# Four edits to a one-core GNN, attention and mixture-of-experts kernel: rolled expert loop, fewer early edge steps, loads and places in another order

## The chip, the cores and the metric

The kernel runs on one core of a Trainium2 chip. The metric is the device time of that core in microseconds. The engines are named PE (TensorE matmul; PEld is its weight load), DVE (VectorE), ACT (ScalarE), POOL (GpSimd) and SP (SyncE, which here only issues DMAs). A q behind an engine's name (PEldq, SPq) is its sequencer, which reads the instructions, does the register work and the waits, and hands the rest on.

## The reference

10,000 nodes of width 512, 10,000 edges sorted by target. All of it in fp32:

```
xn = layernorm(x)
conv(x) = mean over incoming edges of x[src] @ W_l.T + x @ W_r.T + b
gnn = conv2(tanh(conv1(xn)))
q, k, v = split(xn @ w_qkv);  phi(t) = elu(t @ proj) + 1, per head (8 heads of 64)
mix = (phi(q) (phi(k).T v)) / (phi(q) . sum phi(k)) @ w_proj + b_proj
x = x + gnn + mix
e = argmax(layernorm(x) @ Wr + br) of 8 experts;  gate = softmax over the one chosen
x = x + gate * (relu(layernorm(x) @ W1[e] + b1[e]) @ W2[e] + b2[e])
```

## The kernel before, in words

Rows are padded to 10,240: 80 tiles of 128 rows (NT), 20 groups of 4 tiles (NG), 10 pairs of groups (PAIRS). Each engine has its own program, written out by hand as steps, and steps of different engines meet only in semaphores. A matmul of fp32 accuracy is three fp32r matmuls of high and low halves. There are five stages.

1. Nodes (to about 1000 us): layernorm, keys, queries, root products, and the first edge sum.
2. Hidden (to about 1500 us): the first convolution's products and tanh.
3. Mix (to 2124 us): step t is one tile. PE makes the 24-matmul product of tile t-8 (L1363), every fourth step the denominators of a group (L1478), a spread matmul (L1489), and the steps of the second edge sum that `edge_steps` gives to t. An edge step is the item `te`: PE sums edge tile te-3 (L441, L442), POOL makes the low half of tile te-2 (L338), gathers tile te (L385) and scatters tile te-4 with an added DMA (L402). Each scatter waits for the landing of the one before it (`e_sc`), four slots of O and G lie between the engines, and PE's sum of edge tile i waits for what those slots hold. The table `mix_edges` says which steps t below 32 do edge work: none below 6, one from 6 on, and a second one in six steps, so that by t = 32 the edges have caught up with t.
4. Route: per group g, SP loads a part (`part_in`, L663) and an aggregate (`agg_in`, L667), DVE adds them and takes the row statistics (`x2`, L1217 to L1222), POOL makes the scale, ACT normalises, PE turns the rows and makes the logits. DVE picks the expert (`best`), PE ranks (L1568 to L1573), DVE makes the places (`places`, from L1240), and POOL scatters the rows into their expert's region. The first four groups are loaded by hand ahead of the loop, around the last steps of the mix.
5. Expert: 87 tiles (XT) of rows of one expert each. In step s, ACT normalises tile s, PE turns tile s-1, makes the first product of tile s-3 (L1619, L1622), turns the hidden row of tile s-5 (L1629) and makes the second product of tile s-7 (L1609, L1611); DVE handles tiles s-2, s-4, s-6 and s-8. PE and DVE need the tile's expert number in a register: `value_load` reads it from the table (a TENSOR_LOAD and two register instructions). In this kernel `next_expert` does that once per step, at the step's end, and both products of the tile use the same register. The 95 steps are written out (`tile_steps`).

Stages 1 to 3 use loops of the hardware (`eng.Fori`) with some steps written out ahead and behind; stages 4 and 5 are written out.

## Time and profile before

| | us |
|---|---|
| median of 3 runs | 2569.31 |
| lowest and highest | 2567.92, 2574.39 |
| the profiled execution | 2567.92 |
| its span in the trace | 2566.1 |
| granted PE clock, mean over the span | 0.974 |

Busy shares of the span: PE 94%, PEld 75%, DVE 69%, POOL 46%, ACT 43%. A busy PE is one whose modelled matmul times cover the span, which is not the same as a PE at its peak: matmuls overlap in the records. Idle time of an engine counts only where another engine waits for it.

### The profile page before, as it was taken

What the parts mean: (1) busy time and instruction counts of PE and PEld (TensorE: products, weight loads), DVE (VectorE), ACT (ScalarE), POOL (GpSimd) and SP (SyncE); (2) the same over time, 40 slices, a digit from 0 to 9 for tenths busy, and PEclk for the clock granted to TensorE, in tenths of its full rate; (3) what the DMA queues carried; (4) which work ended last, traced back from release to release, by engine and by line L of the source; (5) the groups of instructions that cost most, each with busy time, mean ns of one, the idle gap of its engine ahead of it and who ended that gap; (6) DMA issues with size and microseconds to landing.
All of it is one profiled execution on the core that took longest, in us unless ns stands there. A gap on an engine that the chain in (4) does not pass through costs nothing.

```text
span 2566.1 us, 37715 instructions
## 1 busy us (share of the span) xinstructions
PE 2413.8 (94%) x11497; PEld 1928.4 (75%) x11497; DVE 1761.6 (69%) x3695; ACT 1113.5 (43%) x2051; POOL 1193.1 (46%) x1091
## 2 busy tenths in 40 slices
PE   5999999999999998999999978889999997886997
PEld 4788888888888886888888846667777775665886
DVE  5577777777787774434443347777888758976997
ACT  3455545444444442434443423223333324664664
POOL 5676777666666662000000015655556534762333
PEclk8999999999999998999999989999999998997999
DMA  9866757555555545455444447787888778976664
GB/s 371 268 174 185 204 137 196 152 129 139 143 127 144 143 126 158 184 195 197 174 160 191 156 169 206 196 215 225 234 229 235 225 205 340 356 294 205 216 216 153
DMA packets 160241, 511.60 MB, mean 199 GB/s; under 512 B 30338, under 2 KB 30850, under 8 KB 127602
## 3 DMA queue, kind: packets, MB, share of 16 engines
q1 hardware_dynamic: 110916, 381.71, 41.6%
q0 software_dynamic: 49200, 128.35, 22.7%
q8 instruction: 63, 1.03, 0.2%
q14 instruction: 62, 0.51, 0.1%
HBM read 265.93 MB, written 244.06 MB: 199 GB/s over the span
## 4 chain that ended last, share of the span: by engine, by line
PE 83%; DMA 9%; DVE 3%; issue 2%; ACT 2%; SPq 1%; POOL 1%; POOLq 0%; ACTq 0%; DVEq 0%
PE bank L1363 55%; PE bank L1414 8%; DMA agg_d<-O,eidx 5%; PE bank L1370 5%; PE bank L1619 3%; PE bank L1547 2%; PE bank L1478 2%; PE bank L441 1%; PE bank L1622 1%; PE bank L442 1%; DMA r_agg<-agg_d 1%; PE bank L1609 1%; ACT r_xn L968 1%; PE bank L1611 1%; DMA a_x<-in_x 1%
## 5 line engine op out<-in xcount | busy, mean ns | idle before, releaser
L402 POOL DMA_INDIRECT agg_d<-O,eidx x160 | 274.5, 1716 | 226.2 <-DMA agg_d<-O,eidx 174.5
L338 POOL TENSOR_TENSOR G_low<-G,G_high 128x512 fp32r<-128x512 f32 x160 | 239.5, 1497 | 217.7 <-ACT G_high L463 217.6
L385 POOL DMA_INDIRECT G<-y_d,esrc x80 | 87.4, 1093 | 529.2 <-DMA y_d<-b_y 516.7
L421 DVE SCALAR_TENSOR_TENSOR Sj<-erow,dstf,tri 128x128 f32<-128x128 int32 x160 | 187.9, 1175 | 37.4 <-DMA agg_d<-O,eidx 37.4
L463 ACT CAST G_high<-G 128x512 fp32r<-128x512 f32 x160 | 99.2, 620 | 186.1 <-DVE G L1067 167.8
L810 POOL DMA_INDIRECT out<-x_out,x_id x87 | 83.4, 959 | 153.3 <-DVE x_out L1318 150.8
L938 ACT CAST qz_high<-low 128x512 fp32r<-128x512 f32 x80 | 49.7, 621 | 231.6 <-PE bank L1363 155.6
L430 DVE SCALAR_TENSOR_TENSOR eidx<-cnt,todump,dstf 128x1 int32<-128x1 f32 x160 | 142.0, 887 | 7.6
L766 POOL TENSOR_TENSOR pd<-pd,low 128x512 f32<-128x512 f32 (+1 forms) x80 | 142.1, 1776 | 0.0
L338 POOL TENSOR_TENSOR a_xn_rows_low<-a_x,a_xn_rows_high 128x512 fp32r<-128x512 f32 x80 | 141.6, 1770 | 0.3 <-ACT a_xn_rows_high L836 0.3
L338 DVE TENSOR_TENSOR a_phi_low<-low,a_phi_high 128x512 fp32r<-128x512 f32 x80 | 60.0, 750 | 110.3 <-ACT a_phi_high L831 110.3
L1363 PE MATMUL bank<-Wk_high,xnT_high 128*128 128x512 f32 x320 | 128.6, 402 | 6.3 <-DVE xnT_low L338 6.3
L1076 DVE SCALAR_TENSOR_TENSOR low<-bank,low 128x512 f32<-128x512 f32 x80 | 55.3, 691 | 114.2 <-ACT low L854 114.2
L1142 DVE TENSOR_TENSOR low<-bank,r_in 128x512 f32<-128x512 f32 x80 | 55.3, 691 | 113.9 <-PE bank L1363 113.9
L1363 PE MATMUL bank<-xnT_high,W1r_high 128*128 128x512 f32 x320 | 132.3, 413 | 0.0
L1363 PE MATMUL bank<-W2r_high,hT_high 128*128 128x512 f32 x320 | 130.4, 407 | 1.1 <-DVE hT_low L338 1.1
L1363 PE MATMUL bank<-W2r_low,hT_high 128*128 128x512 f32 x320 | 129.3, 404 | 0.0
L1363 PE MATMUL bank<-W2r_high,hT_low 128*128 128x512 f32 x320 | 128.4, 401 | 0.0
L1363 PE MATMUL bank<-Wk_low,xnT_high 128*128 128x512 f32 x320 | 127.9, 400 | 0.0
L1363 PE MATMUL bank<-xnT_high,Wq_high 128*128 128x512 f32 x320 | 124.7, 390 | 2.8 <-DVE xnT_low L338 1.5
L1363 PE MATMUL bank<-Wk_high,xnT_low 128*128 128x512 f32 x320 | 127.2, 398 | 0.0
L1363 PE MATMUL bank<-aggT_high,W1l_high 128*128 128x512 f32 x320 | 125.5, 392 | 1.5 <-DVE aggT_low L338 1.5
(227 smaller groups left out, 7486.0 us busy)
## 6 DMA issues: line engine op xcount, KB each, us to landing
x_rows<-xs_d SPq DMA_DIRECT2D x87, 260.0 KB, 2.8
agg_d<-zero SPq DMA_DIRECT2D x20, 1040.0 KB, 20.1
b_agg<-agg_d SPq DMA_DIRECT2D x20, 1040.0 KB, 8.8
a_x<-in_x SPq DMA_DIRECT2D x20, 1024.0 KB, 6.9
agg_d<-z_halves SPq DMA_DIRECT2D x20, 1024.0 KB, 6.0
q_d<-q_rows SPq DMA_DIRECT2D x80, 256.0 KB, 2.4
r_d<-r_rows SPq DMA_DIRECT2D x80, 256.0 KB, 3.8
r_in<-r_d SPq DMA_DIRECT2D x20, 1024.0 KB, 6.8
```

The lines of the kernel that those rows point to most:

```text
L338: return eng.tensor_tensor(out_, full, high.bitcast(F32), ALU.subtract)
L385: pool.indirect_dma_start(G[:, j, :], None, table, bass.IndirectOffsetOnAxis(ap=esrc[:, b, j:j + 1], axis=0)).then_inc(e_g[j], 16)
L402: pool.indirect_dma_start(agg, bass.IndirectOffsetOnAxis(ap=eidx[:, j, 0:1], axis=0), O[:, j, 0:width], None, compute_op=ALU.add).then_inc ...
L421: dve.scalar_tensor_tensor(Sj[:, :], row, dstf[:, b, j:j + 1], tri[:, :], ALU.is_equal, ALU.mult, accum_out=cnt[:, j:j + 1]).then_inc(e_cn ...
L430: dve.scalar_tensor_tensor(eidx[:, j, :], cnt1[:, j:j + 1], todump[:, b, j:j + 1], dstf[:, b, j:j + 1], ALU.mult, ALU.add).then_inc(e_s, 1)
L463: act.copy(G_high[:, j % 2, :], G[:, j, :]).then_inc(e_gh, 1)
L766: pool.tensor_tensor(acc[0:rows, :], acc[0:rows, :], low[0:rows, k % 4, :], ALU.add).then_inc(a_ks, 1)
L810: pool.indirect_dma_start(out, bass.IndirectOffsetOnAxis(ap=xid[:, i4, 0:1], axis=0), xo[:, i4, :], None).then_inc(x_sc[i4], 16)
L1363: last = pe.matmul(out_, lhs(l, c), rhs(r, c), start=start and c == 0 and i == 0, stop=stop and c == KC - 1 and i == 2)
L1370: last = pe.transpose(psum[:, c * P:(c + 1) * P], row[:, c * P:(c + 1) * P], ident[:, :])
L1414: last = pe.matmul(bank[c][:, :], axr[l][:, 0, k5 % 4, c * P:(c + 1) * P], aph[r][:, k5 % 2, :], start=first and i == 0, stop=final and i ...
L1619: pe.matmul(bank[3 - b][:, :], xT_[0][:, 1 - b, c, :], W1x[:, bass.ds(e * (KC * P) + c * P, D)], start=c == 0, stop=False)
```

## The change

- `edge_steps`: the second edge step stands in three steps (12, 20, 28), not in six (10, 14, ..., 30). At t = 32 the edges are then three steps behind t, and stay so to the end of the mix.
- SP between mix and route: all four `agg_in` come last, behind the four `part_in`, the last two stores of parts, and their landing.
- `route` on DVE: `places()` of group g-3 stands ahead of `x2(0)` of group g.
- Expert stage: `tile_turns` writes out the first 16 steps, rolls four times 16 steps (s = 16 to 79) into a loop of the hardware, and writes out the rest. The expert number is loaded where it is used: on PE twice per step, on DVE once.

```diff
-def tile_steps(body, tail):
-
-    for s in range(XT + tail):
-        body(s)
+def tile_turns(eng, body, tail):
+    for k in range(16):
+        body(0, k)
+    with eng.Fori(1, XT // 16) as it:
+        for k in range(16):
+            body(it, k)
+    for k in range(XT % 16 + tail):
+        body(XT // 16 + k // 16, k % 16)
...
-            now = 0 if t < 6 else 1 + (t in (10, 14, 18, 22, 26, 30))
+            now = 0 if t < 6 else 1 + (t in (12, 20, 28))
...
             part_in(0, 0)
-            sp.wait_ge(e_mm, 2 * NT)
-            part_in(1, 1)
-            sp.wait_ge(e_sc, 16 * 2 * NT)
-            agg_in(0, 0)
             mix(PAIRS, 5)
-            sp.wait_ge(m_p, NT - TG)
-            agg_in(1, 1)
             mix(PAIRS + 1, 1)
             sp.wait_ge(m_p, NT)
-            agg_in(2, 2)
-            agg_in(3, 3)
             part_in(3, 3)
+            sp.wait_ge(e_gl, 2 * NT)
+            sp.wait_ge(m_st[0], 16 * PAIRS)
+            part_in(1, 1)
             sp.wait_ge(m_st[1], 16 * PAIRS)
             part_in(2, 2)
-            sp.wait_ge(m_st[0], 16 * PAIRS)
+            sp.wait_ge(e_sc, 16 * 2 * NT)
+            for k in range(4):
+                agg_in(k, k)
...
-                x2(0)
                 if active(g, 3, NG):
                     places()
+                x2(0)
...
-            def expert(s):
-                b = s % 2
+            def expert(turn, k):
+                s, b = 16 * turn + k, k % 2
                 if active(s, 7, XT):
-                    e = expert_of[s - 7]
+                    turn7, k7 = lagged(turn, k, 7, 16)
+                    e = pe.value_load(tabE[0:1, bass.ds(16 * turn7 + k7, 1)], min_val=0, max_val=EXP - 1)
                     pe.wait_ge(x_rl, s - 6)
...
                 if active(s, 3, XT):
-                    e = expert_of[s - 3]
+                    turn3, k3 = lagged(turn, k, 3, 16)
+                    e = pe.value_load(tabE[0:1, bass.ds(16 * turn3 + k3, 1)], min_val=0, max_val=EXP - 1)
                     pe.wait_ge(x_lo, s - 2)
...
-                next_expert(s - 2)
```

The same is done on the other engines: each `expert(s)` becomes `expert(turn, k)`, DVE loads ahead of its wait for `x_h`, and POOL's wait is the form with `need_apart`.

What stands in a row on PE in the expert stage, before, in one step (from the register load at the end of a step to the first matmul of the first product; x_table is the table of expert numbers, ISA a register instruction):

```order
L1601 TENSOR_LOAD x_table_144
L1601 ISA x2
L1609 REGISTER_ALU [waits x_out,x_relu_low]
L1609 MATMUL bank<-W_twice,x_relu 128x512
L1611 REGISTER_ALU
L1611 MATMUL bank<-W_low_b_102,x_relu 128x512
L1619 ISA [waits x_hidden_bias_and_rows,x_xnT_low]
L1619 MATMUL bank<-W1x,x_xnT_high 128x512
```

And with the change, the same stretch in the rolled loop:

```order
L1600 TENSOR_LOAD x_table_144
L1600 ISA x2
L1603 ISA [waits x_out,x_relu_low]
L1603 MATMUL bank<-W_twice,x_relu 128x512
L1605 REGISTER_ALU
L1605 MATMUL bank<-W_low_b_102,x_relu 128x512
L1610 ISA
L1610 TENSOR_LOAD x_table_144
L1610 ISA x2
L42 REGISTER_ALU [waits x_xnT_low]
L1614 ISA [waits x_hidden_bias_and_rows]
L1614 MATMUL bank<-W1x,x_xnT_high 128x512
```

A second register load stands between the two products, with the register work for its address and for the two waits. Counted without matmuls, and with the instructions that only wait, PE's sequencer has 13 instructions per step before and 297 per turn of 16 steps (18.6 per step) in the loop.

On SP between mix and route, before (r_part, G and r_agg are the targets of the loads, part_d<-m_x is the store of a part):

```order
L663 DMA r_part_103<-part_d 128x2048 [waits mix_qz,mix_stored0]
L663 DMA G<-part_d 128x2048 [waits edge_summed]
L667 DMA r_agg_106<-agg_d 128x2048 [waits edge_scattered]
L629 DMA part_d<-m_x 128x2048 [waits mix_part]
L667 DMA r_agg_107<-agg_d 128x2048 [waits mix_product]
L629 DMA part_d<-m_x 128x2048 [waits mix_part]
L667 DMA r_agg_108<-agg_d 128x2048 [waits mix_product]
L667 DMA r_agg_109<-agg_d 128x2048
L663 DMA r_part_105<-part_d 128x2048
L663 DMA r_part_104<-part_d 128x2048 [waits mix_stored1]
```

And with the change:

```order
L669 DMA r_part_103<-part_d 128x2048 [waits mix_qz,mix_stored0]
L635 DMA part_d<-m_x 128x2048 [waits mix_part] x2
L669 DMA r_part_105<-part_d 128x2048 [waits mix_product]
L669 DMA G<-part_d 128x2048 [waits mix_stored0,edge_sources_low]
L669 DMA r_part_104<-part_d 128x2048 [waits mix_stored1]
L673 DMA r_agg_106<-agg_d 128x2048 [waits edge_scattered]
L673 DMA r_agg_107<-agg_d 128x2048
L673 DMA r_agg_108<-agg_d 128x2048
L673 DMA r_agg_109<-agg_d 128x2048
```

The aggregate of group 0 (r_agg_106), third in this row before, is now the seventh, behind the last store of a part and a wait for its landing.

## Rows read from the trace of the kernel before

**Rows 1.** Stretches: us, length, busy PE, PEld, DVE, ACT, POOL, PE clock, DMA share, GB/s

```profile
1553.40:1734.80 181.40, 156.56 (x591) 113.18 (x590) 135.94 (x254) 53.62 (x97) 103.53 (x77) 0.92 0.78 207
1740.00:1968.00 228.00, 227.94 (x930) 168.36 (x929) 189.40 (x351) 74.80 (x136) 128.85 (x95) 1.00 0.81 230
...
2145.00:2245.00 100.00, 87.39 (x687) 63.24 (x687) 91.67 (x308) 66.75 (x118) 73.27 (x90) 1.00 0.96 358
2350.00:2530.00 180.00, 179.99 (x1100) 154.88 (x1099) 166.65 (x438) 118.06 (x292) 69.99 (x73) 1.00 0.69 217
```

**Rows 2.** Chain of waits, early mix: start us, us, what

```profile
1701.53 0.76 issue
1702.29 6.95 DMA agg_d<-O,eidx
```

**Rows 3.** The scatter's line, 1543 to 1735 us: duration ns min/median/max, starts

```profile
L402 POOL DMA_INDIRECT agg_d<-O,eidx x27: 1583/1586/2086, 1543.6 to 1729.6; - x27
```

**Rows 4.** Timeline of PE: denominators of steps t = 12 and t = 32

```profile
1553.42 3.63 PE L1478 MATMUL bank<-phi_q,KS 128*40 128x512 f32 x8
...
1734.83 3.63 PE L1478 MATMUL bank<-phi_q,KS 128*40 128x512 f32 x8
```

**Rows 5.** Chain of waits, later mix: denominators of t = 44, 48, 52

```profile
1820.30 3.56 PE bank L1478 x8
...
1848.77 3.56 PE bank L1478 x8
...
1877.23 3.56 PE bank L1478 x8
```

**Rows 6.** The mix loop's line, 1844 to 1845 us, PE's sequencer

```profile
L55 PEldq COMPARE_BRANCH  x1: 215/215/215, 1844.6 to 1844.6; - x1
```

**Rows 7.** Chain of waits, from mix to route

```profile
2124.09 0.69 DVE m_x L1169
...
2125.79 0.76 DVE r_rows L1217
...
2132.40 0.23 POOL veps L797
...
2135.78 0.45 PE bank L1370
```

**Rows 8.** Timeline of SP: the last store of a part

```profile
2124.81 0.34 SPq L629 DMA_DIRECT2D part_d<-m_x  x1
```

**Rows 9.** Timeline of DVE: x2(0) of group 2

```profile
2140.08 0.75 DVE L1217 SCALAR_TENSOR_TENSOR r_rows<-r_agg,rd,r_part 128x512 f32<-128x512 f32 x1 [1.15 <-DMA r_part<-part_d]
```

**Rows 10.** Line L667 (agg_in), 2060 to 2150 us

```profile
DMA to landing us min/median/max: 6.8/9.1/13.3
```

**Rows 11.** Timeline of DVE, expert stage: one step to the next

```profile
2441.33 0.22 DVE L1316 SCALAR_TENSOR_TENSOR x_id<-moe_constants,x_rows 128x1 int32<-128x1 f32 x1
...
2443.79 0.22 DVE L1316 SCALAR_TENSOR_TENSOR x_id<-moe_constants,x_rows 128x1 int32<-128x1 f32 x1
```

**Rows 12.** By line, 2441.3 to 2444.0 us: PE's sequencer in one step

```profile
L1609 PEldq ALU_OP  x2: 32/32/32, 2441.3 to 2443.8; - x2
L1619 PEldq FUSED_REGOPS  x4: 46/46/46, 2441.7 to 2442.1; - x4
L1601 PEldq TENSOR_LOAD <-x_table x1: 318/318/318, 2442.5 to 2442.5; - x1
L1601 PEldq FUSED_REGOPS  x1: 151/151/151, 2442.9 to 2442.9; - x1
L1601 PEldq SEQ_ASSERT  x1: 18/18/18, 2443.1 to 2443.1; - x1
L42 PEldq EVENT_SEMAPHORE  x4: 51/51/51, 2441.6 to 2443.2; - x4
```

More of the change, by code:

```diff
@@ L715, in _ @@
             sp.wait_ge(r_tb, TB)
-            def expert(s):
-                need(sp, x_xn, s - 5)
-                row = sp.value_load(tabS[0:1, s:s + 1], min_val=0, max_val=EXP * REG - P)
-                sp.dma_start(xs[:, s % 16, :], xs_d[bass.ds(row, P), :]).then_inc(x_in[s % 8], 16)
-            tile_steps(expert, 0)
+            def expert(turn, k):
+                s = 16 * turn + k
+                if active(s, 0, XT):
+                    need(sp, x_xn, s - 5)
+                    row = sp.value_load(tabS[0:1, bass.ds(s, 1)], min_val=0, max_val=EXP * REG - P)
+                    sp.dma_start(xs[:, k, :], xs_d[bass.ds(row, P), :]).then_inc(x_in[k % 8], 16)
+            tile_turns(sp, expert, 0)
             for k in range(4):
@@ L804, in _, with expert @@
             group_steps(route, 3)
-            def expert(s):
+            def expert(turn, k):
+                s = 16 * turn + k
                 if active(s, 9, XT):
-                    i4 = (s - 9) % 4
-                    pool.wait_ge(x_o, s - 8)
+                    i4 = (k - 9) % 4
+                    need_apart(pool, x_o, s - 8)
                     pool.indirect_dma_start(out, bass.IndirectOffsetOnAxis(ap=xid[:, i4, 0:1], axis=0),
                                             xo[:, i4, :], None).then_inc(x_sc[i4], 16)
-            tile_steps(expert, 9)
+            tile_turns(pool, expert, 9)
         @block.scalar
@@ L995, in _, with expert @@
             group_steps(route, 2)
-            def expert(s):
-                k, b = s % 16, s % 2
+            def expert(turn, k):
+                s, b = 16 * turn + k, k % 2
                 if active(s, 2, XT):
@@ L1012, in expert @@
                                    scale=xs[:, k, D + 1:D + 2]).then_inc(x_xn, 1)
-            tile_steps(expert, 6)
+            tile_turns(act, expert, 6)
         @block.vector
```

34 lines of the change are left out of this document (14 added, 20 removed).

## The prediction, made before the change was run

> **What bounds the kernel now.** I read the busy shares by stretch first. In the early mix PE is busy for 156.56 of 181.4 us and its clock falls to 0.92; in the later mix it is busy for 227.94 of 228; in the route stretch it has 87.39 of 100 and DVE 91.67; in the expert stage PE has 179.99 of 180 and DVE 166.65 [rows 1]. So the later mix is PE-bound, the early mix is not, and in the expert stage two engines are full at once, which has to be looked at more closely.
>
> The chain of waits says what holds the early mix: one scatter's landing after another, with about 0.8 us of POOL's issue between two [rows 2]. The scatter's own line gives the rate: 27 starts from 1543.6 to 1729.6 us, 26 intervals of 7.15 us [rows 3]. Against it stands PE's own pace: in the later mix four steps take 28.47 us (1820.30 to 1848.77, and again to 1877.23), 7.12 per step with one edge step in each [rows 5]. From step 12 to step 32 PE needs 1734.83 - 1553.42 = 181.4 us [rows 4], where 20 steps at 7.12 would be 142.3: it waits for 39 us, because the second edge steps ask for more scatters than land in the time of the products.
>
> Between mix and route, PE ends with the last product at 2124.09. DVE finishes it and has the first sum of the route (x2 of group 0) under way at 2125.79, 1.7 us after PE's end, since that group's loads are in; its four rows take until 2132.40, and PE starts at 2135.78 [rows 7].
>
> In the expert stage DVE's step repeats every 2443.79 - 2441.33 = 2.46 us [rows 11]. PE's sequencer shows how near PE's side is: it starts the step's first register instruction at 2441.3, its last wait is done at 2443.2 + 0.05, and it stands until 2443.8. Less a normal gap of 0.06 that is 0.49 us of slack, so the 13 instructions that are no matmuls take 1.97 us of 2.46 [rows 12]. The gap is what lies between 2442.5 + 0.318 and 2442.9.
>
> **The change, part by part.** Every term is made against the profiled execution of 2567.9 us (span 2566.1), which lies 1.4 below the median of 2569.3.
>
> *Fewer second edge steps: -21.5 us, and +1.5 later.* Until step 32 three edge steps fewer are asked for (one before step 12, two between 12 and 32), so three scatters fewer at 7.15 us. If scatters still set the pace (26 of them from step 9 to 32 make 186 us, PE's own pace for 23 steps 164), that is the gain: 21.5. The other end is PE's pace: 39.1 less two remaining second edge steps of two matmuls, at 227.94 / 930 = 0.245 us per matmul [rows 1], so 38. The lower end is nothing: no scatter less can cost, but the landings (7 us and more) may stretch with what else is moving. I take 21.5, since the chain is scatter after scatter with no PE piece between. The three steps come back at the end of the mix, in steps that had no edge work before: six matmuls, 1.5 us. That the scatters come later there too is hidden: the last edge sum then stands three products ahead of PE's end, some 17 us, and a landing with its issue takes about 8 [rows 2].
>
> *The loads behind the last store: +14.3 us.* Now x2 of group 0 needs an aggregate that is issued only when the last part's store, itself issued 0.7 us after PE's end at 2124.81 [rows 8], has landed. It is the fifth transfer of 1 MB from there: the store, the parts 3, 1 and 2, aggregate 0. The kernel before has the same row with other names, store, aggregates 2 and 3, parts 3 and 2, the last of them also behind the wait for the store, and DVE gets that fifth one at 2140.08, having waited for it [rows 9]: 15.3 us after the store's issue, 16.0 after PE's end. Against 1.7 before, that is +14.3. Bounds by the landing of the aggregates, 6.8 to 13.3 [rows 10]: at the fastest, straight behind the store's issue, 0.7 + 6.8 = 7.5, so +5.8; with 6.8 for the store and the slowest load behind it 20.8, so +19.1. The next groups cost nothing more: one transfer every 3.1 us (15.3 / 5), while DVE takes 6.6 for a group [rows 7]. PE waits for the first group and is as late as it is. The waits on `e_gl` and on the scatters are met by then. Queued behind SP's new wait are only these loads.
>
> *Places ahead of x2(0): 0.* DVE now waits for PE's rank ahead of 1.65 us of work (6.6 / 4) that it did before the rank. Its step holds the same work, 91.67 of 100 us [rows 1], and runs from rank to rank; 8 parts in 100 remain for the latency, and the choice that PE's next rank needs stands where it stood in that run. Should that cover be gone, a tenth of the 1.65 in each of 17 steps would be 3 us; where a row of a late group waits for its load, the places go out earlier, up to 1 us gained. Bounds -1 and +3.
>
> *The expert stage: +32.3 us.* On DVE the load of the expert number moves to just behind x_out and stays one per step, under 0.7 us of x_out and PE's longer step: nothing. ACT (118 of 180 busy), POOL (70) and SP get register work for the waits, behind idle time. PE is the term. Per step of the loop its sequencer gets 18.6 instructions in place of 13: one whole register load more and 2.6 simple ones. The load's own times are 0.318 + 0.151 + 0.018, with three gaps of 0.06: 0.67. A simple one is 0.03 to 0.05 and a gap: 0.10, so 0.26. That makes 1.97 + 0.67 + 0.26 = 2.90 us, more than the 2.46 of DVE: the sequencer becomes the bound and PE's array idles. Over 64 steps of the loop: 28.2. In written-out steps there is only the second load, 2.64: 0.18 over some 16 full steps, 2.9. Four loop turns, at 0.215 for the branch [rows 6] and a register instruction, 1.2. Bounds: with no gap at all and 0.03 per simple instruction 2.54, so +5; with 0.13 per simple one (four instructions with their matmuls start from 2441.7 to 2442.1 [rows 12]) and 0.7 per load 3.0, so +39.5.
>
> The sum: -21.5 + 1.5 + 14.3 + 0 + 32.3 = +26.6, 2594.5 us.
>
> **Rivals.**
>
> *A: the register load stays hidden, and the kernel isn't slower (12%).* Place: PE's queue in the expert stage; price: the +32.3 go. For it: a sequencer that runs ahead pays a load only out of its lead, and matmuls of 2.3 us lie in each step. Against it: lead helps against latency and not against rate, and the 13 instructions leave 0.49 us, less than the 0.67 of one load. It decides in favour of A if the extra instructions cost below 0.49 together. Time: 2567.9 - 5.7 = 2562.2, within 0.3% of the median. The Trainium skill (Advanced Engine Details and Errata, sections Sequencer Loop and Engine Queue Depths) has other instructions read and queued while one is handled by the sequencer, and 64 places in TensorE's queue; by that alone a load is covered by what is queued, and A holds. What the trace shows against it is the count above.
>
> *B: the early mix falls to PE's pace (15%).* The gain is 38, not 21.5: 2578. For it: the later mix runs one scatter per 7.12 us without PE waiting once, so landings can keep that pace. Against: in the early mix they don't, at 7.15 with PE waiting.
>
> *C: loop turns stall the fetch of instructions (5%).* Place: the branch at the end of each of four turns, on PE above all. Against it: four steps of the mix with a loop turn inside (1844.6 [rows 6], between 1820.30 and 1848.77) take 28.47, the next four without one 28.46 [rows 5]. There PE has a queue of matmuls in front; in the expert loop the sequencer is the bound and would pay in full. Priced as one shortest landing, 6.8 us [rows 10], per turn: +27, 2621. The Trainium skill (Runtime: NRT & Kernel Launch, section Instruction fetch mechanics) says that a taken branch to a page out of the window has to fetch it, and that kernels prefer to be written out for this reason; the loop of the mix doesn't show it.
>
> *D: the mix gains nothing* (the landings stretch, 8%): 2616.
>
> **How the numbers follow.** My own case has 60%: 2594.5, and its range with its bounds combined loosely 2582 to 2606. A 12%, B 15%, C 5%, D 8%. The range for 8 in 10 takes in B, leaves A out, and goes up to where most of C and D lie: 2572 to 2613. From no change a measurement of this kernel can tell about 0.3%, 7.7 us: below 2561.6 is faster, above 2577.0 slower. Most of A lies within (with DVE a little quicker it would be faster); B lies just above it, a third of it within. Faster 5%, same 13%, slower 82%.
>
> **What would show it.** In the changed profile: (1) from the denominators of step 12 to those of step 32 about 167 us (two scatters fewer), still a chain of scatters, and PE's busy share there above 156.56 of 181.4; B would show near 143. (2) PE's last product of the mix some 20 us earlier, and x2 of group 0 about 16 us behind it, waiting for the DMA r_agg<-agg_d; PE idle for some 26 us there. (3) The route's pace the same, with DVE's idle time before r_place. (4) In the expert loop a step of 2.8 to 3.0 us, two register loads per step on PE's sequencer, PE's idle time ahead of the first product put down to issue, DVE well below 93% busy; A would show 2.46. (5) No longer step at a loop turn. If (4) reads 2.46, the forecast is wrong by its largest term.

## The result, and the profile after

The kernel with the change takes 2614.33 us (median of 4 runs, 2612.31 to 2616.13), the kernel before 2568.61 us: ratio 1.0173, 95% interval 1.0155 to 1.0191, or +45.7 us. Forecast were +26.6 and 2594.5 (2572 to 2613). The direction was right, the size was not, and the time lies just outside the range.

The profiled executions differ by 2612.5 - 2566.1 = 46.4 us of span. Cut at four events that both traces have, this is where it went:

| stretch | before | after | difference | forecast |
|---|---|---|---|---|
| start to DVE's last m_x of the mix | 2124.09 | 2106.05 | -18.0 | -20.0 |
| from there to x2(0) of group 0 | 1.70 | 16.20 | +14.5 | +14.3 |
| from there to the first turn of a hidden row | 217.3 | 235.5 | +18.1 | 0 |
| first to last turn of a hidden row | 208.8 | 240.6 | +31.8 | +32.3 |
| from there to the end | 14.2 | 14.2 | 0 | 0 |

Four of the five came within 2 us. The third, the route, is the miss. A part of the first match is luck: 2.6 of its 18.0 us lie ahead of the mix, in code that the change leaves alone (the first denominators start at 1481.1, before at 1483.7).

The busy shares of the kernel after by stretch (us, length, busy PE, PEld, DVE, ACT, POOL, PE clock, DMA share, GB/s), to be held against [rows 1]. The stretches are the early mix (t = 12 to 32), the later mix, the route and the expert stage, placed where they lie in this trace:

```profile
1548.90:1712.20 163.30, 152.66 (x587) 109.32 (x586) 128.93 (x241) 51.25 (x93) 90.71 (x68) 0.96 0.80 218
1740.00:1968.00 228.00, 226.79 (x923) 166.90 (x922) 189.57 (x351) 74.51 (x136) 128.58 (x96) 1.00 0.82 230
2170.00:2296.00 126.00, 98.59 (x767) 71.00 (x768) 103.28 (x348) 74.58 (x129) 71.68 (x103) 1.00 0.88 333
2373.00:2560.00 187.00, 170.49 (x974) 131.66 (x973) 155.21 (x390) 105.04 (x261) 61.90 (x65) 1.00 0.59 183
```

In the early mix PE is busy for 93% where it had 86%. In the route no engine is full any more: DVE has 82% where it had 92%, PE 78% for 87%, the DMA share fell from 0.96 to 0.88. In the expert stage PE has 91%, DVE 83%. A stage that got longer while every engine idles more has no engine as its bound but a ring of waits, or a sequencer.

**The route.** The waits of the kernel after, 2160 to 2300 us (engine and line, what it waited for, us in total, times, longest):

```profile
PE bank L1370 <- ACT r_xn L974: 19.1, 29, 1.1
DVE r_place L1248 <- PE bank L1573: 16.9, 14, 1.2
ACT r_top_exp L990 <- DVE r_top L1235: 16.5, 14, 1.2
```

Before, in as long a stretch, the first of these had 5.5 us, the second one wait of 1.4, and the third one wait of 0.9. Now DVE waits for PE's rank in each of the 14 groups, ACT's exp waits for DVE in each, and PE waits for ACT's rows in two places of each.

Before, the chain of waits ran through PE and ACT alone. One period of it, from rank to rank (start us, us, what), is 8.75 us:

```profile
2228.60 0.45 PE bank L1573 x4
...
2232.03 1.51 ACT r_xn L968 x2
...
2237.35 0.45 PE bank L1573 x4
```

In the kernel after it walks round by way of DVE once per group. Kernel after (start us, us, what), one period, shortened to the places where it changes its engine:

```profile
2225.22 0.46 PE bank L1573 x4
...
2225.70 0.19 DVE r_place L1248
...
2226.75 0.82 DVE r_rows L1223
...
2231.77 0.17 DVE r_top L1235
...
2232.07 0.81 ACT r_xn L974
...
2232.93 0.66 PE bank L1370 x4
...
2234.55 0.21 PE bank L1568
...
2235.09 0.46 PE bank L1573 x4
...
2235.58 0.19 DVE r_place L1248
```

Read it as a ring: PE's rank ends, DVE makes the places (0.84 us), then all three of x2(0), x2(1), x2(2) (4.9 us), then starts `best`; ACT's exp takes what `best` has subtracted, and row 2's normalisation stands behind that exp in ACT's queue; PE turns row 2, makes logits 1, and only then comes the next rank. One round is 2235.58 - 2225.70 = 9.88 us, against 8.75 before. All 20 places, first and last start (line, count, ns min/median/max, starts), of the kernel before and then of the kernel after:

```profile
L1242 DVE TENSOR_TENSOR r_place<-bank,r_run x20: 182/191/193, 2150.4 to 2314.5; 128x32 f32<-128x32 f32 x20
```

```profile
L1248 DVE TENSOR_TENSOR r_place<-bank,r_run x20: 190/192/192, 2146.9 to 2330.0; 128x32 f32<-128x32 f32 x20
```

164.1 us became 183.1. Sixteen rounds of 1.13 us more are 18.1.

**From mix to route.** DVE in the kernel after, last product of the mix and first sum of the route:

```profile
2106.05 0.69 DVE L1175 TENSOR_TENSOR m_x<-bank,m_x 128x512 f32<-128x512 f32 x1 [4.75 <-PE bank L1363]
2122.25 0.75 DVE L1223 SCALAR_TENSOR_TENSOR r_rows<-r_agg,rd,r_part 128x512 f32<-128x512 f32 x1 [14.60 <-DMA r_agg<-agg_d]
```

16.2 us apart, as forecast from the fifth transfer of [rows 9]. The chain there is the last store (2106.78, 5.43 us), then SP's issue of the one part that waits for it, then the aggregate (2112.59, 9.63 us); the other two parts were issued while the store was under way.

**The expert stage.** PE's sequencer in one step of the loop, kernel after, by line, 2441.2 to 2444.0 us, to be held against [rows 12]:

```profile
L1600 PEldq TENSOR_LOAD <-x_table x1: 306/306/306, 2442.0 to 2442.0; - x1
L1603 PEldq FUSED_REGOPS  x1: 46/46/46, 2442.8 to 2442.8; - x1
L1605 PEldq ALU_OP  x1: 32/32/32, 2442.9 to 2442.9; - x1
L1610 PEldq TENSOR_LOAD <-x_table x1: 363/363/363, 2443.1 to 2443.1; - x1
L1614 PEldq FUSED_REGOPS  x4: 46/46/46, 2441.3 to 2443.9; - x4
```

Two loads where there was one, and no wait in between that lasts: from 2441.3 on the next register instruction starts within about 0.1 us of the end of the one before it. PE's array waits for its own sequencer. The stage as a whole, by the turns of a hidden row, before and then after (first and last start):

```profile
L1629 PE MATMUL bank<-ident,x_h x87: 273/327/329, 2343.1 to 2551.9; 128*128 128x128 f32 x87
```

```profile
L1624 PE MATMUL bank<-ident,x_h x87: 272/327/328, 2357.7 to 2598.3; 128*128 128x128 f32 x87
```

One turn of the loop, and ten steps inside it (the turn of a hidden row, one per step):

```profile
L1624 PE MATMUL bank<-ident,x_h x17: 327/327/328, 2387.3 to 2433.8; 128*128 128x128 f32 x17
...
L1624 PE MATMUL bank<-ident,x_h x11: 327/327/328, 2395.9 to 2424.2; 128*128 128x128 f32 x11
```

46.5 us for 16 steps is 2.91 per step (forecast 2.90); inside the turn it is 2.83, so the turn of the loop costs 46.5 - 16 x 2.83 = 1.2 us. What it consists of (2429 to 2431.3 us):

```profile
L1600 PEldq TENSOR_LOAD <-x_table x1: 569/569/569, 2429.9 to 2429.9; - x1
...
L88 PEldq ALU_OP  x1: 32/32/32, 2429.4 to 2429.4; - x1
L88 PEldq COMPARE_BRANCH  x1: 228/228/228, 2429.4 to 2429.4; - x1
L88 PEldq FUSED_REGOPS  x1: 88/88/88, 2429.7 to 2429.7; - x1
```

The branch with its register work takes about 0.5 us and the load behind it 0.57 where others take 0.31; the rest lies in the first steps of the new turn, which stay slow. There is no stall of microseconds (rival C had 6.8 per turn). Only three of the four turns cost this: at the end of the last one, where the loop is left, the steps are hardly longer. Over all 64 steps the turns make 3.8 us.

### The profile page after: what moved, and what is told of

Read it like the earlier page. It is cut to its first block, busy times and chain, and to the rows that moved or that the text cites. A ratio compares the mean times of both kernels' runs of the same rounds, so it can differ in the third digit from the quotient of the medians.

```text
span 2612.5 us, 38702 instructions
## 1 busy us (share of the span) xinstructions
PE 2423.5 (93%) x11497; PEld 1916.2 (73%) x11498; DVE 1769.3 (68%) x3696; ACT 1115.4 (43%) x2051; POOL 1177.8 (45%) x1091
## 4 chain that ended last, share of the span: by engine, by line
PE 75%; DMA 11%; DVE 7%; issue 3%; ACT 2%; SPq 1%; POOL 1%; DVEq 0%; POOLq 0%; ACTq 0%
PE bank L1363 50%; DMA agg_d<-O,eidx 8%; PE bank L1414 8%; PE bank L1370 5%; PE bank L1614 4%; PE bank L1478 2%; DVE st L1226 1%; DVE r_rows L1223 1%; PE bank L1617 1%; PE bank L447 1%; PE bank L1547 1%; PE bank L448 1%; ACT r_xn L974 1%; DMA a_x<-in_x 1%; DVE pd L1188 1%
## 5 line engine op out<-in xcount | busy, mean ns | idle before, releaser
L427 DVE SCALAR_TENSOR_TENSOR Sj<-erow,dstf,tri 128x128 f32<-128x128 int32 x160 | 195.4, 1221 | 38.8 <-DMA agg_d<-O,eidx 38.5
L1363 PE MATMUL bank<-spare_high,hT_made_high 128*128 128x512 f32 x320 | 126.3, 395 | 0.0
```

Of the source, the lines that this page charges most:

```text
L427: dve.scalar_tensor_tensor(Sj[:, :], row, dstf[:, b, j:j + 1], tri[:, :], ALU.is_equal, ALU.mult, accum_out=cnt[:, j:j + 1]).then_inc(e_cn ...
L1363: last = pe.matmul(out_, lhs(l, c), rhs(r, c), start=start and c == 0 and i == 0, stop=stop and c == KC - 1 and i == 2)
```

## The experiments

Each kernel ran beside the kernel before on the same chip, whose medians there were 2565.5, 2566.2, 2566.3, 2566.4 and 2565.8. A difference below is against that median; so is the +45.7 of the kernel after (against 2568.6). With four runs of a kernel the 95% interval of such a difference is some 4 us to either side, in places 8, so differences of 2 or 3 us between two of these kernels are settled by their traces or not at all.

**Each edit alone.** Four kernels, each the kernel before with one of the four edits. `e3_places_only`:

```diff
-                x2(0)
                 if active(g, 3, NG):
                     places()
+                x2(0)
```

> The kernel before with one edit: places() ahead of x2(0) on DVE. Theory 1 (a ring): the profile after shows a route group every 9.88 us (x2(0) of groups 5 to 18 from 2157.5 to 2295.7), before 8.75, because the ring rank (PE) -> places -> x2(0), x2(1), x2(2) -> best (DVE) -> exp and normal(2) (ACT) -> turn, logits, rank (PE) now holds one x2 more. Then this edit alone costs 14 to 16 groups of 1.13: +16 to +18 us, 2585 to 2587, and the group period is 9.88. Theory 2 (the recorded one, hidden): -1 to +3, the slow groups come from the loads that stand later, and then this run is 2568 to 2572 with 8.75 per group.

Measured: 2587.6, +22.1 (ratio 1.0088, 1.0071 to 1.0104). The period is 9.88 and the twenty places take 182.7 us:

```profile
L1242 DVE TENSOR_TENSOR r_place<-bank,r_run x20: 191/192/192, 2153.7 to 2336.4; 128x32 f32<-128x32 f32 x20
```

The loads stand as before here, so they aren't the cause of the slow groups. The edit explains 18.6 us of it (182.7 against 164.1). The profiled run also reached the mix 3.6 us later (1487.3 against 1483.7), in code that no edit touches; over all runs this varies from 1481 to 1487.

`e2_loads_only`, SP's order alone (the diff is the one shown with the change):

> The kernel before with one edit: on SP the four agg_in last, behind the last store of a part. Theory 1: x2 of group 0 starts 16 us after PE's last product of the mix instead of 1.7, everything behind it is as late, and nothing is given back: +14.3 us, 2583. Theory 2: part is given back in the first groups, since before the fifth load made group 2 start at 2140.08 instead of 2139.0 and groups 3 and 4 wait too: +11 to +13. Theory 3 (the loads also slow the route's period): over +20, with more than 8.75 us per group.

Measured: 2576.7, +11.2 (1.0052, 1.0035 to 1.0069). x2(0) starts 15.55 us behind the last m_x (2118.27 to 2133.82), and the next groups come at 6.6, 6.6, 9.0 and 9.1 us, where before they came at 6.6, 7.7, 8.0 and 9.1: that makes 31.3 us for four groups against 31.4, so nothing comes back there. From the last m_x to the first turn of a hidden row the trace has 232.8 us, before 219.0: +13.8. That is theory 1 in the mechanism. The median reads 2.6 us less; in the profiled run the mix ended 5.8 us earlier than before, in code that this edit doesn't touch, and the interval (9 to 18 us) holds 13.8. Theory 2 fitted the median by luck.

`e4_roll_only`, the expert stage alone:

> The kernel before with one edit: the expert stage rolled, two register loads per step on PE. Theory 1: the stage costs what it costs in the kernel after, 240.5 against 208.8 us from the first to the last turn of a hidden row: +31.8, 2600.4, with 2.83 us per step in the loop, 2.65 in the written-out steps behind it and some 1.2 us at each of three or four loop turns. Theory 2: part of it comes from the late route or other loads and this run shows under +25.

Measured: 2602.3, +36.8 (1.0137, 1.0120 to 1.0154). The stage itself takes what it takes in the kernel after:

```profile
L1627 PE MATMUL bank<-ident,x_h x87: 272/327/328, 2345.7 to 2586.4; 128*128 128x128 f32 x87
```

240.7 us against 208.8: +31.9. The other 5 us of the median are not in the stage, and the interval (31 to 40 us) holds 31.9. The first hidden row is turned 2.6 us later in this trace, since its mix, whose code is as before, ended 3.4 us later.

`e1_mix_only`, three second edge steps:

```diff
-            now = 0 if t < 6 else 1 + (t in (10, 14, 18, 22, 26, 30))
+            now = 0 if t < 6 else 1 + (t in (12, 20, 28))
```

> The kernel before with one edit: the second edge step in three steps, not six. Theory 1: PE ends the mix 18 us earlier, as in the kernel after, and nothing downstream eats it: 2550.6, ratio 0.993. Theory 2: the last scatter now lands later against PE's end, and since here the aggregate of group 0 is loaded behind all scatters ahead of three other loads, part of the gain is lost in the wait for it: up to 10 us less gain, 2558 to 2560.

Measured: 2563.2, ratio 0.9984 (0.9969 to 0.9999), runs from 2552.6 to 2568.2: 2.3 us faster, and the least repeatable kernel so far. The last m_x comes at 2112.37, 11.7 us earlier, and then the gain goes. The chain of this kernel behind PE's end:

```profile
2103.29 4.79 DMA agg_d<-O,eidx
...
2108.83 4.73 DMA agg_d<-O,eidx
...
2113.58 0.33 SPq L667
...
2113.95 0.43 SPq L629
```

The last scatter is issued at 2108.8 and lands at 2113.56. SP waits for that landing ahead of the aggregate of group 0 (L667), and both last stores of parts (L629) stand behind it in SP's queue. So two things wait for the last scatter: x2(0), which starts 7.6 us behind the last m_x (before: 1.7; the 10.7 and 19.3 in some expectations are counted from 3 us earlier, the start of the last products), and the part of group 2, for which DVE waits:

```profile
2119.95 0.75 DVE L1217 SCALAR_TENSOR_TENSOR r_rows<-r_agg,rd,r_part 128x512 f32<-128x512 f32 x1 [5.98 <-DMA r_agg<-agg_d]
...
2138.03 0.75 DVE L1217 SCALAR_TENSOR_TENSOR r_rows<-r_agg,rd,r_part 128x512 f32<-128x512 f32 x1 [4.94 <-DMA r_part<-part_d]
```

The forecast had the late scatters down as hidden.

That three second edge steps shorten the mix doesn't rest on one trace. From the denominators of step 12 to those of step 32 it takes 177.9 to 184.8 us in the eleven traces with six, 160.2 to 167.1 in the seven with three, and 167.7 and 168.7 in the two with four.

The four alone add up to -2.3 + 11.2 + 22.1 + 36.8 = 67.8, the change gives 45.7, which is more apart than the noise of four differences. The mix edit and SP's order belong together: beside the rolled stage the two of them bring 33.5 - 36.8 = -3.3 (`e5_places_back`, next, against `e4_roll_only`), where alone they sum to +8.9. (Each of the two numbers is uncertain by some 6 us.)

**One edit taken back.** `e5_places_back` is the kernel after with places() behind x2(0) again:

> The kernel after, with places() behind x2(0) again. Theory 1 (ring with one x2 more): the group period falls from 9.88 back to 8.75 and the time by some 18 us, to about 2596, which is what was forecast for the whole change. Theory 2 (the period came from the loads): 9.88 stays and the time is 2612 to 2615.

Measured: 2599.7 (2591.5 to 2602.9), +33.5, which is 12 us less than the kernel after. The period is 8.75 again and the twenty places take 165.4 us in its trace, 17.7 less. Theory 1, if a little short in the median.

`e7_loads_back` is the kernel after with SP's order of before:

> The kernel after, with the loads between mix and route as before. Theory 1: with three second edge steps the last scatter is issued at PE's end of the mix, so the aggregate of group 0 comes late in either order: as with the mix edit alone, x2 of group 0 starts 10.7 us behind PE's last product and not 19.3 as in the kernel after, so this gains 8 to 9 us of the 14.3 forecast: 2605. Theory 2 (the recorded one, the aggregate is in as soon as PE ends): 14 us, 2600.

Measured: 2609.1 (2601.0 to 2613.5), +42.9: by the differences the order of the loads costs 3 us in this company (5 by the medians themselves), with four runs spread over 12.5 us. The traces say 7.4 us: from the last m_x to the first turn of a hidden row it takes 244.3 us here and 251.7 in the kernel after. The profiled run is this kernel's slowest, since its mix ended 7.2 us later than that of the kernel after (2113.21), most of it ahead of step 32, where the edit doesn't reach. So the cost is 3 to 7 us, not the 14.3 of the forecast, and theory 1 (8 to 9) is near but not shown. x2(0) starts 7.6 us behind the last m_x (2113.21 to 2120.81), and group 2 waits for its part until 2138.77. So at least half of what the forecast charged to the loads would have been paid to the last scatter anyhow.

**Is it the ring?** `e6_exp_late` leaves DVE's order as in the kernel after and cuts the ring at ACT:

```diff
-                if active(g, 2, NG):
-                    act.wait_ge(r_ch, CH * (g - 2) + 2)
-                    act.activation(te[:, :], td[:, :], ACT.Exp).then_inc(r_e, 1)
                 if active(g, 1, NG):
                     normal(2)
                     turned(1)
+                if active(g, 2, NG):
+                    act.wait_ge(r_ch, CH * (g - 2) + 2)
+                    act.activation(te[:, :], td[:, :], ACT.Exp).then_inc(r_e, 1)
+                if active(g, 1, NG):
                     normal(3)
```

> The kernel after, with ACT's exp moved behind normal(2) and turned(1), so that PE's row 2, logits 1 and rank no longer stand behind the choice by way of ACT's queue. The order on DVE stays as in the kernel after. Theory 1: the ring goes by way of ACT's queue, and cut there the period falls to 8.2 to 9.0 and the time by 14 to 18 us, to 2597 to 2601. Theory 2 (DVE itself has too much work or its reads are late): the period stays at 9.88 and the time at 2612 to 2615. Theory 3: the rank's own wait for the choice closes the ring too, nearly as long: 9.3 to 9.6, 2603 to 2610.

Measured: 2593.4 (2588.5 to 2597.5), +27.2, 18.5 less than the kernel after. The places are where the change puts them, and still:

```profile
L1249 DVE TENSOR_TENSOR r_place<-bank,r_run x20: 191/192/193, 2150.1 to 2313.5; 128x32 f32<-128x32 f32 x20
```

163.4 us, 8.76 per group. That settles it: the edit costs through the place of one instruction of 0.2 us on ACT, the exp, behind which the row stands that PE needs ahead of its rank. It also says that DVE's order alone is harmless.

`e11_rows_first` tried the same way of thinking on the kernel before: ACT's copy of the logits behind the next group's first two rows, PE turning these two before the logits.

```diff
+                if active(g, 1, NG):
+                    turn_row(0)
+                    turn_row(1)
                 if active(g, 2, NG):
                     turn_logits()
                 if active(g, 1, NG):
-                    turn_row(0)
-                    turn_row(1)
                     logits(0)
```

> The kernel before with another order in the route on ACT and PE: ACT's copy of the logits of a group stands behind the first two normalised rows of the next group, and PE turns these two rows before it turns the logits. Theory 1: the period of 8.75 us is a ring over PE's logits, ACT's copy of them, two normalised rows and PE's turn of row 0; with the copy (0.68 us and its waits) out of it the period falls to 8.0 to 8.4, where DVE's 8.02 us of work per group is the floor: -6 to -13 us over 18 groups, 2553 to 2560. Theory 2 (the choice comes later, since the logits are turned later, and the ring over best closes instead): 8.7 to 9.2, 2565 to 2573. Theory 3: the DMA share of 0.96 is the bound, the period stays 8.6 or more, 2563 to 2566.

Measured: 2564.9, ratio 1.0001 (0.9985 to 1.0017). The period did fall, from 8.75 to 8.52 and not to 8.2; two of the late groups then came 11.5 us apart, and nothing was left. The chain in this trace is DVE alone, with its small gaps, so a ring 0.7 us shorter was worth 0.23: DVE's own work lay just beneath. Transfers are near their limit as well. The DMA share is 1.00 from 2160 to 2280 us, and ahead of the first of the two late groups DVE waits 3.1 us for POOL's scatter of rows to land; before, the same wait took 1.1.

**What the expert stage is paid for.** Several more kernels have their stage to compare, by the first and last turn of a hidden row. `e8_two_loads` and `e16_load_between` are written out with a second register load, ahead of the second product (next to the first load) and between the products:

```diff
-                    e = expert_of[s - 7]
+                    e = pe.value_load(tabE[0:1, s - 7:s - 6], min_val=0, max_val=EXP - 1)
```

> The kernel before, the expert stage written out as it is, with a second register load per step on PE ahead of the second product. Theory 1 (PE's sequencer is bound by the number and length of its instructions): 1.97 + 0.67 = 2.64 us per step in place of 2.46, over 80 steps +14 us, 2579 to 2580 against 2565.5. Theory 2 (a load is covered by queued matmuls): 2.46 and 2565.5. Theory 3 (only the loop is dear): below +4.

> The kernel before, written out, with the second register load ahead of the first product, behind the wait and the matmuls of the second. With it ahead of the second product (next to the first load, before the wait) the step was 2.72 and the time 2588. Theory 1 (rate): the same, 2586 to 2590. Theory 2 (position): more, 2.46 + 0.5 = 2.9 to 3.1 us per step, stage 245 to 262, 2602 to 2619.

`e9_three_loads` adds a third, whose value nobody uses:

> The kernel before, expert stage written out, with three register loads per step on PE: one at the step's end, one ahead of the second product, one ahead of the turn of the hidden row, whose value nobody uses. Two loads took 2.72 us per step in place of 2.46. Theory 1 (PE's sequencer sets the step, each load costs its full time on it): 2.72 + 0.67 to 0.75 = 3.4 to 3.5 us per step, 2588 + 80 x 0.7 = 2644. Theory 2 (a load that stands behind matmuls in the queue is hidden, only its place just ahead of a waiting product costs): 2.7 to 2.9 per step, 2588 to 2602.

Measured: 2588.1 (two), 2586.6 (two, one between), 2646.2 (three). In this order their rows are

```profile
L1629 PE MATMUL bank<-ident,x_h x87: 273/328/328, 2346.7 to 2577.8; 128*128 128x128 f32 x87
```

```profile
L1629 PE MATMUL bank<-ident,x_h x87: 272/327/328, 2341.8 to 2569.4; 128*128 128x128 f32 x87
```

```profile
L1630 PE MATMUL bank<-ident,x_h x87: 299/327/444, 2347.5 to 2632.5; 128*128 128x128 f32 x87
```

231.1, 227.6 and 285.0 us against 208.8. The third load costs 53.9 us over some 84 steps, 0.64 each, its full time; the second, which had 0.49 of slack to use up by the forecast's count and should have cost 0.18, cost 22 us or 0.27 each. Whether it stands ahead of a wait or behind one makes 3.5 us in the stage. For a third load that is a rate and not a latency, and the second isn't hidden either: A is out.

`e10_held` is the rolled stage in which the second product takes the register of the first product where it can (20 loads per turn in place of 32), `e15_loads_at_end` the rolled stage with all loads kept, but placed at the end of the step as in the kernel before:

```diff
-                    e = pe.value_load(tabE[0:1, bass.ds(16 * turn7 + k7, 1)], min_val=0, max_val=EXP - 1)
+                    e = held[k - 4] if k >= 4 and k - 4 in held else pe.value_load(...)
```

> The rolled expert stage alone (mix, loads and places as before), but the second product takes the register that the first product of the same tile loaded four steps earlier in the same turn; only steps 0 to 3 of a turn load twice: 20 loads per turn, not 32. Theory 1 (loads are the main price): DVE sets the step again, 2.46 to 2.55 in steps 4 to 15, 2.83 in steps 0 to 3, and the loop turns keep their 1.2 us: stage 208.8 + 64 x 0.05 + 16 x 0.35 + 5 = 222, time 2579. Theory 2 (the register work for addresses and waits in a loop costs as much as the loads): 2.65 to 2.75 per step, stage 230, 2587 or more.

> The rolled expert stage alone, as many register loads as in the kernel after, but in 15 of 16 steps both loads for the next step stand at the end of the step, ahead of the waits of the next products, where the kernel before has its one. Theory 1 (rate: each of PE's register instructions takes its time wherever it stands): 2.83 us per step as with the loads between the products, stage 238 to 241, time as the rolled stage alone, 2602 (2600 to 2604). Theory 2 (position: a load behind a wait for DVE's low half adds its 0.67 us to the ring, one ahead of the wait is covered): 2.55 to 2.7 per step, stage 225 to 233, 2585 to 2594.

Measured: 2589.9 and 2608.6. Their stages:

```profile
L1633 PE MATMUL bank<-ident,x_h x87: 272/327/328, 2344.8 to 2575.1; 128*128 128x128 f32 x87
```

```profile
L1632 PE MATMUL bank<-ident,x_h x87: 273/327/328, 2349.2 to 2597.3; 128*128 128x128 f32 x87
```

230.3 and 248.1 us. Twelve loads fewer per turn save 10.3 us over 64 steps, and 21.5 us of the 31.8 stay, as theory 2 says. But its reason is not shown. Steps 3 to 14 of a turn, one load each, average 2.63 us in the trace (in three of the four turns they alternate between some 2.36 and 2.95), where the count of instructions gives 1.97 + 0.26 = 2.23, hidden under DVE's 2.46. So the count alone fails for a step with one load. Here that load stands between the two products and PE's array idles 0.2 to 0.4 us ahead of the first product; in the kernel before it stands at the step's end. Whether its place or the loop's register work costs the 0.16 us per step, no run separates: a written-out stage with one load between the products wasn't made.

With the count of the kernel after (18.6 per step) but the loads early the stage is 7.5 us longer, not shorter: with two loads per step an early place is no better. The loads themselves last longer there, 0.41 us on the average over 32 steps against 0.36; two per step make 0.10 us, and the step is 0.11 longer. Why they last longer is open.

`e17_pe_written_out` has the rolled stage on SP, POOL, ACT and DVE, and PE as before:

> The rolled expert stage on SP, POOL, ACT and DVE, with PE written out and one load per step as before. The forecast put these four at nothing. Theory 1: nothing, 2.46 per step, 2564 to 2568. Theory 2 (DVE's own load now stands between x_out and x_t with 92 parts in 100 of its step filled, and its loop turns stall): 2.5 to 2.65 per step and 0.5 to 1 us per turn, +5 to +15, 2571 to 2581.

Measured: 2562.3, ratio 0.9984 (0.9974 to 0.9994), and a stage shorter than before:

```profile
L1638 PE MATMUL bank<-ident,x_h x87: 272/327/328, 2340.6 to 2544.7; 128*128 128x128 f32 x87
```

204.1 us, 2.40 per step for 2.47. Four engines' loop turns and register work cost nothing, and DVE gains: x_h there starts 0.24 us behind x_t (2442.37, 2442.61), before 0.32 (2442.22, 2442.54). That 0.08 is about the 0.07 per step that the stage lost. Its likely source is DVE's register load, which now stands ahead of x_t and of the wait for x_h; no run tried that alone. All of the rolled stage's cost is on PE.

**The tail of scatters, and a better kernel.** `e13_four_doubles` has second edge steps at 12, 18, 24 and 30, `e18_stores_first` three of them and SP's stores ahead of the wait:

```diff
-            sp.wait_ge(e_sc, 16 * 2 * NT)
-            agg_in(0, 0)
             mix(PAIRS, 5)
-            sp.wait_ge(m_p, NT - TG)
-            agg_in(1, 1)
             mix(PAIRS + 1, 1)
+            sp.wait_ge(e_sc, 16 * 2 * NT)
+            agg_in(0, 0)
+            agg_in(1, 1)
```

> The kernel before with the second edge step in four steps (12, 18, 24, 30), so that the edges are two steps behind at t = 32. With three of them PE ended the mix 11.6 us earlier, but the last scatter landed after PE's end and SP, which waits for it ahead of the last stores of parts, issued these at 2113.95 and 2114.90, 5 us behind; the median gained only 2.3 us. Theory 1 (the tail of scatters eats the gain): with one step of room the wait on SP is met nearly at once, x2 of group 0 starts 2 to 5 us behind PE's last product and not 10.7, PE ends 8 to 10 us earlier than before: 2556 to 2560, better than three. Theory 2 (the gain of the mix is itself noise): 2563 to 2567.

> The kernel before with three second edge steps and one more edit on SP: both last stores of parts are issued ahead of the wait for the last scatter and of the aggregates 0 and 1. With the mix edit alone the stores stood behind that wait, x2 of group 0 started at 2120.02, group 2 came 11.5 us after group 1, and the median was 2563. Theory 1 (the wait on SP's queue holds the stores, and these the part of group 2): group 2 comes 6.6 to 8 us after group 1 and the time falls by 3 to 4 us, 2559 to 2560. Theory 2 (the last scatter sets everything, the stores don't matter): 2562 to 2565.

Measured: 2559.9 (0.9970, 0.9955 to 0.9985) and 2560.5 (0.9973, 0.9955 to 0.9991), both faster than before. That they beat the three steps alone (2563.2) isn't settled, as the intervals overlap. With four, the last scatter has landed when SP asks for it, and x2(0) starts 1.7 us behind the last m_x again (2109.99, 2111.69). Group 2 still comes 10.9 us after group 1, as its part stands behind the late stores. That is theory 1.

With the stores first, group 2 follows group 1 after 6.6 us and not 11.5, as theory 1 says, but x2(0) pays for it:

```profile
2100.98 6.52 DMA agg_d<-O,eidx
...
2112.56 0.76 DVE r_rows L1216
```

The last scatter, now beside a store, lands 6.7 us behind the last m_x (2100.82), where with the mix edit alone it landed 1.2 behind, and x2(0) starts 11.7 us behind and not 7.6. From the last m_x to the first turn of a hidden row it takes 227.5 us against 227.9. So the trace shows next to nothing gained by the stores' order; this kernel's lead over `e1_mix_only` is an earlier end of the mix, which kernels with the same three steps differ in anyway.

`e19_combined_four` and `e20_combined_three` put together what helped or was taken to help: stores first, places behind x2(0), the stage rolled on all engines but PE, and four or three second edge steps.

> A version meant to beat both kernels: second edge step in four steps (12, 18, 24, 30), both last stores of parts ahead of the wait for the last scatter, places behind x2(0), the expert stage rolled on SP, POOL, ACT and DVE but written out on PE with one register load per step. Theory 1 (the gains add: -6.4 for the four steps, -4.1 for the other engines' stage, some of the stores' 3): 2553 to 2557, ratio 0.995 to 0.996. Theory 2 (the stage's gain of DVE was in the state of that run): 2558 to 2561.

> The same with the change's table, three second edge steps (12, 20, 28). Theory 1: with the stores out of the scatter's way three steps are as good as four, since PE ends the mix earlier by one more scatter: 2552 to 2557, within 2 us of the version with four. Theory 2 (the last scatter gates the first aggregate and three leave it no room): 2 to 4 us behind the version with four.

Measured: 2558.6 (0.9971, 0.9956 to 0.9986) and 2555.3 (0.9963, 0.9945 to 0.9981; runs from 2549.8 to 2566.5). The one with three beats the kernel before by some 10 us, and so the kernel after by some 56, with a spread of single runs as wide as that gain. That three is better than four here is not settled: the intervals overlap, and the profiled run of the one with four is one of its slowest (2566.4).

## Why the forecast missed

*Fewer second edge steps.* The chain of scatters was the right bound, and the number came near: from step 12 to 32 163.4 us (forecast 167), and the last m_x 18.0 us earlier (forecast 20.0), 2.6 of them from ahead of the mix. The three steps that come back late cost more than six matmuls: from step 32 to the last m_x it takes 390.9 to 395.0 us in the traces with three, 389.0 to 390.1 in those with six. (The bound of 38 counts two remaining second steps where the table has three; it moves nothing.) What failed is the sentence that the late scatters are hidden at the end. It took the last edge sum's lead of 17 us and one landing of 8; but the scatters run as a chain there too, each issued as the one before it lands, and the last one lands 2.6 us behind the start of the last m_x (before, 15.5 us ahead of it). By itself that eats all but 2.3 us (`e1_mix_only`); in the kernel after it is paid inside the next term.

*The loads behind the last store: +14.3.* Measured +14.5 between the same two events, and +11.2 as an edit alone (13.8 in its trace). The working by the fifth transfer held. As a share of the change it is smaller, 3 to 7 us (`e7_loads_back`), since the last scatter would have held the first aggregate anyway. Two terms that were summed share a wait.

*Places ahead of x2(0): 0, bounds -1 and +3.* This is the failed step. Measured +18.1 in the change, +22.1 as an edit alone. The forecast looked at DVE's load, 92 parts in 100 of a step, and said that the choice which PE's next rank needs "stands where it stood in that run". In DVE's own row it does. Counted from PE's rank, which now starts that row, it stands one x2 of 1.65 us later, and it is from there that the ring counts. By that count the old ring was 9.88 - 1.65 = 8.23 us, an estimate, with 0.5 us of room beneath the 8.75 that PE and ACT set; so 1.13 us came out per group, in 16 groups. The word "cover" was read as DVE's idle share, while what was needed was the slack of the path from rank to rank. ACT's exp in that path is on no row that the forecast used.

*The expert stage: +32.3.* Measured +31.8. The sum held better than its parts, which is luck in part. The steps of the loop take 2.83 us and not 2.90, which makes 23.3 us over 64 steps where the forecast had 28.2. The turns of the loop make 3.8 us where it had 1.2 (sign 5, no longer step at a turn, did not hold), and the written-out steps 4.6 where it had 2.9. That a step with a second load is bound by PE's sequencer held, and a third load costs its 0.64 us in full; the count of instructions is good to about 0.1 us per step there (2.64 forecast for two loads written out, 2.69 to 2.73 measured) and fails for the loop's steps with one load (`e10_held`). DVE's part, put at nothing, is a gain of 0.07 us per step that PE hides.

*Rivals.* A fell: the stage paid for the second load in part and for a third in full. The Trainium skill (Advanced Engine Details and Errata, sections Sequencer Loop and Engine Queue Depths) has other instructions queued while one is handled, up to 64 for TensorE. The trace doesn't bear out that this covers a load here: `e9_three_loads` shows 0.64 us paid in each of some 84 steps. B did not come (163.4 us, not 143). C did not come: 1.2 us per turn. By the Trainium skill (Runtime: NRT & Kernel Launch, section Instruction fetch mechanics) a taken branch has to fetch a page out of the window; here the branch took 0.23 us and no stall of microseconds followed; whether a fetch is a part of the 1.2 us per turn, no run here shows. D did not come as told, but its result did for the mix edit alone. The missed case, the places on the critical path, was not among the rivals at more than +3.

*The range.* It held every cost but one in full width; the places had bounds of 4 us from a share of idle time, and an order that moves 1.65 us of work across a wait could have been bounded by that work itself: 16 x 1.65 = 26.

## What to carry to other kernels

When work is moved across a wait, find the ring through that wait, count it round by round on every engine it passes, and compare it with the period; an engine's idle share is not the ring's slack. When several engines run hand-written queues, a wait in one queue (SP's, ACT's) holds what stands behind it, though that never needed it: look for what a wait holds up, check what moving it ahead disturbs (the stores put first slowed the scatter by as much as they gained), and put a short instruction behind the row that the next engine wants. Count a sequencer's instructions like an engine's work, and expect their full cost once the slack is gone; a little below that point they can cost already, as the steps with one load in `e10_held` did. Costs that share a slack or a wait don't add. When an edit is worth a few us, compare the stretch behind it in the traces as well as the medians: here the end of the mix moved by up to 12 us between kernels with the same code up to there.

## What the runs showed of the hardware

- A register load on PE's sequencer, the third in a step, cost 0.64 us in full (`e9_three_loads`). The load's own record is not of one length: 0.31 us in the kernel before, 0.36 on the average over 32 steps of the kernel after with some of 0.56, and with a median of 0.66 in `e17_pe_written_out`, where it stands once per step and the step is short (2.40 us), so that a longer record costs nothing there.
- PE's other register instructions last 0.03 to 0.05 us with 0.06 between two; with 2.6 of them per step more a step took 2.83 us inside a turn of the loop, against 2.69 to 2.73 with two loads written out.
- A turn of the loop costs 1.2 us on PE where its sequencer is the bound (the branch itself 0.23), and nothing on the four engines of `e17_pe_written_out` that have slack.
- In the early mix the scatters follow one another every 7 us or so with three or with six second steps (6.9 to 7.4 over all traces). Kernels with the same code up to there differ in the end of the mix by up to 12 us: with three steps the last m_x came at 2112.4, 2113.2, 2109.5, 2106.6, 2106.3, 2106.1 and 2100.8, with six at 2118.3 to 2128.0.
- A scatter with an added DMA, next to the end of the mix, landed 4.7 us after its issue, and 6.5 us after it with a 1 MB store beside it.
